# A division in the recurrence done by a seed and a cubic correction instead of a reciprocal

## The diff under test

The reciprocal goes. ScalarE reads the clamped denominator's bits as an integer and takes Exp of a scaled and shifted copy, which gives a seed near 1/den. VectorE multiplies the denominator by the seed (t), and a cubic in t, factored into a linear and a quadratic term, corrects it: GpSimd multiplies the numerator by the seed, VectorE by the linear term, ScalarE squares t plus a constant, VectorE adds and multiplies. The output scale, which the last product had, is folded into kb after its exponentials by a Copy on ScalarE. GpSimd does its new product ahead of the next unit's clamps, and in the slots those clamps move one slot later. ScalarE does the next unit's two exponentials directly behind the seed. The parts are eight, placed in five steps over 21 points of a batch.

```diff
+            def seed_num(n):                      # gpsimd
+                pool.wait_ge(num, n + 1)
+                pool.wait_ge(seeded, n + 1)
+                nc.gpsimd.tensor_tensor(fwd[:, :], fwd[:, :], seed[:, :], ALU.mult).then_inc(seeded_num, 1)
...
                         elif k == 2:
                             add_num(n)
+                            seed_num(n)
+                        elif k == 3:
                             clamp(n + 1, (n + 1) % 2)
...
+            def scale_v(n, par):                  # scalar
+                nc.scalar.activation(kb[par][:, :], kb[par][:, :], ACT.Copy, scale=flat_osc[:, ds(n, 1)]).then_inc(scaled, 1)
+            def make_seed(n):
+                act.wait_ge(den_ok, n + 1)
+                nc.scalar.activation(seed[:, :], rec[:, :].bitcast(i32), ACT.Exp, bias=seed_bias[:, :], scale=SEED_SCALE).then_inc(seeded, 1)
+            def square(n):
+                act.wait_ge(t_known, n + 1)
+                nc.scalar.activation(bwd[:, 0:T], rec[:, :], ACT.Square, bias=centre[:, :]).then_inc(squared, 1)
+            def wkv_point(l, b, q):
+                n, step = unit_at(l, b, q)
+                if step == 2:
+                    make_seed(n)
+                    if n + 1 < NW:
+                        exps(n + 1, (n + 1) % 2)
+                if step == 3:
+                    square(n)
+                    if n + 1 < NW and n + 1 != C:
+                        scale_v(n + 1, (n + 1) % 2)
...
                     split_g(s + u0)               # scalar, a slot
                     split_w(l, s, DOWN_PIECES, here)
+                    if seeds is not None:         # third slot of four
+                        make_seed(n)
+                        exps(n + 1, 1 - at)
                     if up:
                         silu(s + (u0 + 1), 1 - par)
+                    if squares is not None:       # fourth slot of four
+                        square(n)
+                        scale_v(n + 1, 1 - at)
...
-                elif part in (5, 6):              # vector
-                    if part == 5:
-                        dve.wait_ge(den, n + 1)
-                        link(nc.vector.tensor_scalar(rec[:, :], rec[:, :], 1e-8, None, ALU.max))
-                    half = slice((part - 5) * T // 2, (part - 4) * T // 2)
-                    link(nc.vector.reciprocal(rec[:, half], rec[:, half]))
-                else:
-                    dve.wait_ge(num, n + 1)
-                    nc.vector.scalar_tensor_tensor(flat_ratio[:, ds(q * T, T)], fwd[:, :], osc_n, rec[:, :],
-                                                   ALU.mult, ALU.mult).then_inc(wkv, 1)
+                elif part == 5:
+                    dve.wait_ge(den, n + 1)
+                    nc.vector.tensor_scalar(rec[:, :], rec[:, :], 1e-8, None, ALU.max).then_inc(den_ok, 1)
+                elif part == 6:
+                    dve.wait_ge(seeded, n + 1)
+                    nc.vector.tensor_tensor(rec[:, :], rec[:, :], seed[:, :], ALU.mult).then_inc(t_known, 1)
+                elif part == 7:
+                    dve.wait_ge(t_known, n + 1)
+                    dve.wait_ge(seeded_num, n + 1)
+                    link(nc.vector.scalar_tensor_tensor(fwd[:, :], rec[:, :], REAL_ROOT, fwd[:, :], ALU.subtract, ALU.mult))
+                else:
+                    dve.wait_ge(squared, n + 1)
+                    nc.vector.scalar_tensor_tensor(flat_ratio[:, ds(q * T, T)], bwd[:, 0:T], RISE, fwd[:, :],
+                                                   ALU.add, ALU.mult).then_inc(wkv, 1)
...
-                    quarter = (dict(mid=(1,), end=(2,)), dict(mid=(3,), end=(4,)), dict(mid=(5,)), dict(mid=(6,), end=(7,)))
+                    quarter = (dict(mid=(1,), end=(2,)), dict(mid=(3,), end=(4,)), dict(mid=(5,), end=(6,)), dict(end=(7, 8)))
```

More of the change, by code:

```diff
@@ L18 @@
 from contextlib import ExitStack
+import math
 import numpy as np
@@ L47, with unit_at @@
 E30 = float(np.float32(np.exp(np.float32(30.0))))
+BITS = 2.0 ** 23
+CURVE = 1.0 / math.log(2.0) * 2.0 ** (1.0 - 1.0 / math.log(2.0))
+SEED_SCALE = -math.log(2.0) / BITS
+SEED_BIAS = 127.0 * math.log(2.0) - 0.5 * math.log(CURVE)
+T_LO, T_HI = CURVE ** -0.5, CURVE ** 0.5
+T_MID, T_HALF = (T_LO + T_HI) / 2, (T_HI - T_LO) / 2
+CUBIC = np.polynomial.Chebyshev([0, 0, 0, 0, 1], domain=[T_LO, T_HI]).convert(kind=np.polynomial.Polynomial, domain=[-1, 1]).coef
+CUBIC = -CUBIC[1:] / CUBIC[0]
+FACTOR = -float(CUBIC[3])
+ROOTS = np.polynomial.polynomial.polyroots(CUBIC)
+REAL_ROOT = float(max(ROOTS, key=lambda r: r.real).real)
+PAIR = min(ROOTS, key=lambda r: r.real)
+CENTRE, RISE = float(PAIR.real), float(PAIR.imag) ** 2
+POINTS, STEPS = 21, ((1,), (2, 3), (4, 5), (6,), (7, 8))
+def unit_at(l, b, q):
+    count = C if l == 0 else (*LATE, 0)[b]
+    first = b * C + C if l == 0 else NW - sum(LATE[b:])
+    if b == B - 1 or not 0 <= q < POINTS:
+        return None, None
+    stride = POINTS // count
+    return (first + q // stride, q % stride) if q // stride < count and q % stride < len(STEPS) else (None, None)
 def build(nc, x, kt, cond, wdec, ub, gates, bias, scale1, wts, out):
@@ L97, in build @@
         rec = sb("rec", [P, T])
+        seed_bias, centre = sb("seed_bias", [P, 1]), sb("centre", [P, 1])
         condb = ekv[:, :].rearrange("p (b n) -> p b n", b=B)
@@ L114, in build @@
         rA, rB, rC, rD = sb("rA", [P, D]), fwd, rec, bTs
-        zrow = rA
+        seed, zrow = rA, yb[1]
         oh = [ekv, eukv]
@@ L189, in build @@
         den, num = sem("den"), sem("num")
+        scaled, osc_known = sem("scaled"), sem("osc_known")
+        den_ok, seeded = sem("den_ok"), sem("seeded")
+        t_known, squared = sem("t_known"), sem("squared")
+        seeded_num = sem("seeded_num")
         wkv = sem("wkv")
@@ L352, in products @@
                     pool.wait_ge(wkv, n)
+                pool.wait_ge(scaled, n + 1)
                 nc.gpsimd.tensor_tensor(ekv[:, :], ek[par][:, :], kb[par][:, :], ALU.mult).then_inc(kv, 1)
@@ L433, in _ @@
                 pool.sem_inc(raw_landed, 1)
+        flat_osc = osc[:, :, :, :].rearrange("p l b c -> p (l b c)")
         @block.scalar
@@ L444, in exps @@
                 nc.scalar.activation(euk[par][:, :], kb[par][:, :], ACT.Exp, bias=ul[:, ds(n, 1)]).then_inc(exp_u, 1)
+            def scale_v(n, par):
+                if isinstance(n, int) and n == 0:
+                    act.wait_ge(osc_known, 1)
+                nc.scalar.activation(kb[par][:, :], kb[par][:, :], ACT.Copy, scale=flat_osc[:, ds(n, 1)]).then_inc(scaled, 1)
[15 more added lines that the diff above has]
+                        scale_v(n + 1, (n + 1) % 2)
             def part(l, kind, t, j, q):
@@ L460, in part @@
                         act.wait_ge(y_out, 16 * SLOTS[0])
+                    elif t == 1:
+                        act.wait_ge(spare_zero, 48)
                     nc.scalar.activation(btok[par][:, :], XT[:, :], ACT.Copy).then_inc(xT_sb, 1)
@@ L528, in _ @@
                 exps(n, n)
+                scale_v(n, n)
+            make_seed(0)
+            square(0)
             for l in range(LAYERS):
@@ L541, in _ @@
                     exps(2, 0)
+                    scale_v(2, 0)
+                    make_seed(1)
+                    square(1)
                     for t in range(2):
@@ L546, in _ @@
                     exps(3, 1)
+                    scale_v(3, 1)
+                    make_seed(2)
+                    square(2)
                     for t in range(2, 4):
@@ L550, in _ @@
                     exps(4, 0)
+                    scale_v(4, 0)
+                    make_seed(3)
+                    square(3)
                 split_tile(l, 0, 0)
@@ L565, in batch @@
                         split_g(u)
+                        wkv_point(l, b, 3 * k - 1)
                         if k in (0, 2, 4):
@@ L572, in batch @@
                             silu(u + 1, (k + 1) % 2)
+                        wkv_point(l, b, 3 * k)
                         for kind, j, q in (todo[1:] if k == 7 else todo):
                             part(l, kind, b * 4 + (j if kind == "fin" else 4 + j), j, q)
[L575 to L579, removed]
+                        wkv_point(l, b, 3 * k + 1)
                         if last and k == 0:
@@ L605, in _, with slot @@
                 silu(u0, 0)
-                def slot(s, par, up=True, ahead=True, first=False):
+                def slot(s, par, up=True, ahead=True, first=False, seeds=None, squares=None):
                     here = changed(s)
@@ L612, in slot @@
                     split_w(l, s, DOWN_PIECES, here)
+                    if seeds is not None:
+                        n, at = seeds
+                        make_seed(n)
+                        exps(n + 1, 1 - at)
                     if up:
                         silu(s + (u0 + 1), 1 - par)
+                    if squares is not None:
+                        n, at = squares
+                        square(n)
+                        scale_v(n + 1, 1 - at)
```

(41 more changed lines are left out.)

## The program it belongs to

```python
ek  = jnp.exp(jnp.minimum(kf, 30.0));  ekv = ek * vf          # here v is k
# nf, df / nb, db: a = a * decay + ekv_t, b = b * decay + ek_t, forwards and in reverse
euk = jnp.exp(jnp.minimum(u + kf, 30.0))
num = nf + nb - ekv + euk * vf
den = df + db - ek + euk
base = sigmoid(r) * (num / jnp.maximum(den, 1e-08))            # r is x
out  = base * (0.8 + 0.2 * tf)
```

## The kernel as it stood

| | before |
|---|---|
| median of three runs | 1417.88 us |
| the profiled execution | 1417.81 us, span 1416.1 us |
| mean granted TensorE clock | 0.901 of full speed |
| TensorE busy | 1097.3 us, 77% |
| VectorE busy | 884.3 us, 62% |
| ScalarE busy | 519.7 us, 37% |
| GpSimd busy | 590.5 us, 42% |
| the chain that ended last | TensorE 48%, VectorE 27%, issue 10%, DMA 6% |

### One profiled run, no edit

How to read it: one execution, slowest core, us unless ns; L and a number is a source line. 1 busy time by engine, 2 the same in 40 slices (tenths; PEclk the granted TensorE clock), 3 DMA queues, 4 the chain that set the end, 5 groups by cost and what they waited for, 6 DMA issues and landing times.

```text
span 1416.1 us, 21186 instructions
## 1 busy us (share of the span) xinstructions
PE 1097.3 (77%) x6029; PEld 995.9 (70%) x6030; DVE 884.3 (62%) x1051; ACT 519.7 (37%) x775; POOL 590.5 (42%) x412
## 2 busy tenths in 40 slices
PE   0078878878969798878826989997868799999761
PEld 0077777778858787767715889896768788998750
DVE  7979797984656756776773867664844534223551
ACT  3133333331143433444342433322134544334451
POOL 6746454540026656656551533210024344333442
PEclk9999888989979999989956999998989999999885
DMA  5311111101265534464635111011256757445763
GB/s 205 117 30 38 46 45 37 46 30 37 79 200 125 130 70 75 77 178 97 168 57 204 45 45 46 30 38 38 74 182 153 224 137 185 85 74 137 232 187 45
DMA packets 49426, 143.31 MB, mean 101 GB/s; under 512 B 7216, under 2 KB 7216, under 8 KB 49328
## 3 DMA queue, kind: packets, MB, share of 16 engines
q0 software_dynamic: 21824, 53.49, 19.1%
q1 hardware_dynamic: 27504, 88.73, 18.4%
HBM read 102.09 MB, written 40.11 MB: 100 GB/s over the span
## 4 chain that ended last, share of the span: by engine, by line
PE 48%; DVE 27%; issue 10%; DMA 6%; DVEq 4%; ACT 3%; POOL 1%; ACTq 1%; SPq 0%; POOLq 0%
PE h L1101 10%; PE h L1102 9%; PE h L1103 9%; DVE rec L699 5%; DVE bwd L687 4%; PE Y L1121 4%; PE Y L1117 4%; PE Y L1118 4%; DVE fwd L686 3%; DMA x_d<-yb,slot_i 3%; DMA out_x<-yb,slot_i 3%; PE LG L1089 2%; DVE w_lo L737 2%; PE XT L1092 2%; DVEq L746 2%
## 5 line engine op out<-in xcount | busy, mean ns | idle before, releaser
L1101 PE MATMUL h<-w_hi,xTh 128*128 128x352 f32 x1112 | 397.8, 358 | 69.6 <-DVE w_lo L751 31.8
L1102 PE MATMUL h<-w_lo,xTh 128*128 128x352 f32 x1112 | 383.4, 345 | 0.0
L1103 PE MATMUL h<-w_hi,xTl 128*128 128x352 f32 x1112 | 382.0, 344 | 0.0
L1101 PEld LDWEIGHTS h<-w_hi,xTh 128*128 128x128 f32 x1112 | 232.1, 209 | 81.2 <-issue 70.0
L1102 PEld LDWEIGHTS h<-w_lo,xTh 128*128 128x128 f32 x1112 | 231.5, 208 | 0.0
L1103 PEld LDWEIGHTS h<-w_hi,xTl 128*128 128x128 f32 x1112 | 229.9, 207 | 0.0
L758 DVE TENSOR_TENSOR g<-g,h 128x352 f32<-128x352 f32 x150 | 78.0, 520 | 193.7 <-PE h L1103 185.6
L385 POOL DMA_INDIRECT bTs<-base_d,slot_i x86 | 110.3, 1283 | 204.1 <-DVE slot_i L926 175.8
L732 DVE TENSOR_TENSOR gTl<-GT,gTh 128x384 fp32r<-128x384 f32 x150 | 83.4, 556 | 158.4 <-ACT gTh L478 157.4
L395 POOL DMA_INDIRECT out_x<-yb,slot_i x46 | 88.4, 1921 | 211.4 <-ACT yb L496 179.7
L1117 PE MATMUL Y<-w_hi,gTh 128*128 128x512 f32 x417 | 170.1, 408 | 4.1 <-ACT gTh L478 4.1
(11 more groups left out here) (163 smaller groups left out, 1669.5 us busy)
## 6 DMA issues: line engine op xcount, KB each, us to landing
raw<-in_wts SPq DMA_DIRECT2D x56, 704.0 KB, 5.1
raw<-in_wts SPq DMA_DIRECT2D x28, 768.0 KB, 6.7
kb<-in_kt POOLq DMA_DIRECT2D x32, 256.0 KB, 3.1
base_d<-yb SPq DMA_DIRECT2D x32, 256.0 KB, 2.0
xacc<-in_x SPq DMA_DIRECT2D x16, 256.0 KB, 6.6
x_d<-xacc SPq DMA_DIRECT2D x16, 256.0 KB, 2.0
xacc<-x_d SPq DMA_DIRECT2D x16, 256.0 KB, 9.3
out_x<-xacc SPq DMA_DIRECT2D x16, 256.0 KB, 2.0
```

Source lines behind the costliest of these rows:

```text
L1101: nc.tensor.matmul(ps_[par][:, 0:F], hi, w_hi[:, at:at + F], start=(c == 0), stop=False)
L1102: nc.tensor.matmul(ps_[par][:, 0:F], hi, w_lo[:, at:at + F], start=False, stop=False)
L1103: last = nc.tensor.matmul(ps_[par][:, 0:F], lo, w_hi[:, at:at + F], start=False, stop=(c == C - 1))
```

## Expected

VectorE was taken to set the pace in layer 0's first three shared batches, with layer 1's nearer TensorE's limit. Gains of 22 and 4 us less 13 lost in layer 0's slots made 13 us saved: 1405 us, between 1382 and 1425.

## On the chip

New time over old: 1.0326, so slower.

The kernel became slower: 1462.99 us (1460.84 to 1468.65) against 1416.39 us in the same rounds, a ratio of 1.0326 with a 95% interval of 1.0296 to 1.0355. The profiled execution took 1460.84 us.

The account below looks back on a forecast made before the run.

Parts of the forecast that it names:

- The step that failed: Layer 0's shared batches: twelve units at 1.8 us less VectorE, 21 us, under TensorE's 35.7 us of waits; counted as 22 gained.
- Layer 1's batches: Layer 1's shared batches, seven units: nearer to TensorE's own limit, so only 4 us gained.
- The slots: Layer 0's slots, nine units: seed, exponentials and table loads ahead of SiLU lose some 1.5 us each, 13 us.
- the prediction's own sum: Layer 0's slots: two table loads and three activations, 4.5 us, against 1.75 us of reciprocal ahead of the same gate.
- The start: First four units: gain about nothing, since a hop to ScalarE and one to GpSimd replace the reciprocal.
- 1.8 us a unit: VectorE, each unit: 3.50 us of reciprocals less 1.74 us of added product and fused operation; 56 us over 32 units.
- a way to the other side: Layer 0's slots lose 32 us by ScalarE's denominator wait, batches give back 15: about 1435 us; any slower outcome 0.20.

## Afterwards

### Why the prediction was wrong

1. **The outcome: 46.6 us slower, where 13 us faster was forecast** (22 and 4 us gained in the shared batches of the two layers, 13 lost in layer 0's slots). Its main cause is the order of instructions on two engines that run their lists in order, not the new arithmetic. With the seed and the exponentials moved from ahead of SiLU to the end of the slot the kernel took 1443.44 us (1.0164 of the kernel before); with VectorE's step moved behind the split of the next tile in the shared batches it took 1442.37 us (1.0152); with both 1422.32 us (1.0028), against 1462.99 us (1.0326) as changed. Two moves that leave all operations in place take back 40.7 us. The 0.28% that is left, with a VectorE that is lighter, is point 6.

2. **The step that failed: VectorE's saved time in layer 0's batches was counted at its full price, 22 us gained.** The step took some 21 us less of VectorE to be 22 us less of the batches, since TensorE waited longer there, 35.7 us for gates and router tiles. Measured: 11.2 us lost (299.1 us before, 310.3 after). Two things were wrong in it. First, the price: the kernel before with its reciprocals left out, 42 us less of VectorE in those batches, gained only 18.6 us there, so the 21 us that the change saves could have brought some 9 us by that rate, an estimate. Second, the placement: the argument looked at what stands ahead of gate, where the wait did fall (18.1 to 9.5 us in two batches), and not at what the new points put behind gate. There a step of the recurrence (a sum and two scans, a sum and the clamp, or the product with the seed) came ahead of the split of the next tile, and TensorE's wait for that tile rose from 1.8 to 13.7 us. With that one step moved behind the split the wait was 0.8 us and the batches took 300.2 us. Half of the 11.2 us is not the waiting itself: in the first three batches TensorE was busy 201.2 us, before the change 195.5, for as many matmuls, at a mean granted clock of 0.83 to 0.88 in a batch instead of 0.87 to 0.91. With the step behind the split it was 195.2 us, at 0.88 to 0.91.

3. **Layer 1's batches were to gain 4 us and lost 9.2**, by the same placement: TensorE's wait for the tile there rose from 2.2 to 15.5 us, and with the split moved ahead it was 3.4 us and the stretch took 260.5 us (262.1 before).

4. **The slots: the mechanism was right, the size too small.** A loss of 13 us was counted, from two table loads and three activations ahead of SiLU against 1.75 us of reciprocal; 20.3 us was measured. By the prediction's own sum, 4.5 less 1.75 us, each unit is 2.75 us later at the gate, of which it let 1.5 show in TensorE's time; no row gave that share. ScalarE's wait for the clamp (1.66 us in one slot of the changed kernel, since ScalarE's list stands still there) was not in the sum. What made the loss larger than the sum, though, was TensorE's clock. Windows of the two kernels over the slots of layer 0 (length; busy us and instructions of TensorE, its weight loads, VectorE, ScalarE, GpSimd; granted clock; DMA share, GB/s), first before, then after:

```profile
414.00:756.60 342.60, 261.19 (x1411) 230.75 (x1411) 227.35 (x226) 145.48 (x215) 199.85 (x140) 0.89 0.51 118
```

```profile
430.00:793.00 363.00, 270.76 (x1413) 240.22 (x1411) 207.90 (x226) 161.49 (x242) 212.03 (x149) 0.86 0.49 113
```

   TensorE's waits for gate in these stretches, before and after (total us, times, longest):

```profile
PE GT L1109 <- DVE g L758: 26.4, 18, 3.6
```

```profile
PE GT L1195 <- DVE g L852: 37.6, 19, 3.4
```

   That is 11.2 us more of waiting, under the 13 us counted. About 9.6 us is TensorE itself, 270.76 against 261.19 us for as many matmuls (1413 and 1411), at a mean granted clock of 0.86 instead of 0.89. One slot shows how: the same matmul ahead of a wait of 1.94 us for gate, and behind it.

```profile
568.76 0.32 PE L1188 MATMUL h<-w_lo,xTh 128*128 128x352 f32 x1
...
576.94 0.49 PE L1188 MATMUL h<-w_lo,xTh 128*128 128x352 f32 x1
```

   From 566 to 572.3 us the granted clock was 1.00 (2.4 GHz), from 578 to 580 us 0.50 (1.2 GHz); at 582.16 us the matmuls are back at 0.32 us. With the seed and the exponentials at the end of the slot the wait for gate was 17.5 us, TensorE's busy time 260.06 us and the mean clock 0.89.

5. **The start was to come out even and lost 4.9 us.** The hops were counted, the weight roundings not: ScalarE did them behind the seed and the square of the unit in progress. With both moves and the roundings first, the first router matmul came at 80.0 us (81.6 as changed, 76.7 before), so that explains 1.6 us. The other 3.3 us are, by the trace of that run, the hops: VectorE stood 3.2 us for the four seeds and 4.9 us for GpSimd's four products, 8.1 us, and was busy 4.7 us less than before (63.45 and 68.17 us). No run tested them apart.

6. **Why a lighter VectorE gains nothing even with both moves.** Layer 0's batches then take 299.4 us, as before. One reason is that VectorE's saving came out smaller than the 1.8 us a unit that were counted: in two batches of layer 0, eight units, it was busy 8.8 us less (131.80 and 122.96 us), not 14.4. The product (886 ns in the changed kernel) was priced about right, from a row that is a subtraction of two tiles (992 ns), but the unit's four scans took 55.4 us in those batches, 47.0 before, while GpSimd was busy 97.9 us, 81.4 before. That GpSimd's longer list stretches the scans is argued, not tested. The other reason is a new chain. VectorE in a batch, from clamp to gate, in the kernel before and in the changed one with both moves (start, length, idle before):

```profile
175.71 0.42 DVE L697 TENSOR_SCALAR rec<-rec 128x512 f32<-128x512 f32 x1
176.16 3.54 DVE L699 RECIPROCAL rec<-rec 128x256 f32<-128x256 f32 x2
179.74 0.52 DVE L758 TENSOR_TENSOR g<-g,h 128x352 f32<-128x352 f32 x1
```

```profile
180.34 0.42 DVE L786 TENSOR_SCALAR rec<-rec 128x512 f32<-128x512 f32 x1
...
181.55 0.92 DVE L789 TENSOR_TENSOR rec<-rec,rA 128x512 f32<-128x512 f32 x1 [0.32 <-ACT rA L500]
184.46 0.52 DVE L852 TENSOR_TENSOR g<-g,h 128x352 f32<-128x352 f32 x1 [1.99 <-ACT g L548]
```

   From the clamp's start to gate's it is 4.03 us before and 4.12 us after: the way through ScalarE (seed, two exponentials, table load, SiLU) is as long as the reciprocal was. In the two batches VectorE waited 14.7 us for what it had not waited for before: 8.5 for SiLU, 3.7 for the seed, 2.5 for GpSimd's product. That reading is from the traces; a run that put ScalarE's seed behind SiLU and VectorE's steps behind gate to test it made the batches 318.2 us long by new waits of TensorE in two of them (11.1 us for the low part of g, 9.9 us for the sum that frees its output tile), and left VectorE's wait for SiLU at 10.5 us, so it is not shown by an experiment that this chain is what holds the gain back.

The prediction named a way to the other side, 1435 us: ScalarE's wait ahead of SiLU costs the slots 32 us, and the batches give back only 15. That chain is what happened in the slots, at 20.3 us. The batches did not give back anything: they lost 20.4 us, by VectorE's order behind gate.

### What to carry to other kernels

When work moves between engines that run their lists in order, price each new instruction by what stands behind it in its list, not by its own engine's busy time: here 50 us less on the second busiest engine went with 46.6 us more in all. List for each hand-over to the busiest engine (gate, the next tile, the low part of g, the sum that frees a PSUM tile) what the new schedule puts ahead of it, including a wait for another engine and a table load. And measure what an operation's removal is worth by leaving it out, before building what replaces it: in the start and layer 0's batches, which stand ahead of the routing that the missing quotient changes, the reciprocals were worth 26.5 us, 0.47 of the 56 us that 16 units keep VectorE busy with them.

### What the runs showed of the hardware

- A clamp on VectorE took 0.42 us in a batch (at 180.34 us, with both moves) and 2.42 us in a slot (at 568.42 us, in the changed kernel), with the same shape. In the slot it ended 0.3 us after a sum on GpSimd:

```profile
568.69 1.85 POOL L406 TENSOR_TENSOR fwd<-fwd,eukv 128x512 f32<-128x512 f32 x1
```

  In the batch a sum on GpSimd started 0.16 us behind the clamp, and the clamp was not held. The Trainium skill, "SBUF — State Buffer", section "Who interferes with whom", says that a VectorE instruction in a mode with two ports, which this form of operation can enter, and a GpSimd instruction exclude each other: the one that issues first has a shared pair of ports for its whole length. The trace agrees as far as the clamp ended just behind the whole sum, with 2.42 against 0.42 us; which of the two came first it does not settle, since the clamp's row starts first in both places. It is no part of the loss: the clamp took 2.38 us in a slot of the kernel before.

- A table load took 1.28 us, and the next activation began with its end (in a slot of the changed kernel 572.75 plus 1.28, SiLU at 574.05). The Trainium skill, "ScalarE: Activation LUTs", section "What ACT_TABLE_LOAD costs", adds a drain of about as much to each switch; no such time stands in these rows. Putting the exponentials beside the seed did keep the number of loads nearly where it was (60 after, 58 before), and in the slots it was their place ahead of SiLU that cost: with them at the end of the slot, and as many loads, the kernel took 1443.44 us instead of 1462.99.

- TensorE's waits went with a second cost: in layer 0's slots 11.2 us more of waiting for gate and 9.6 us more of TensorE's own time at a lower mean granted clock (0.86, 0.89 before), and both came back when the seed and the exponentials went to the end of the slot.
